# Query, key and odd-head scores read in PSUM in a local-attention kernel

### What does this kernel compute?

```python
def _layer(x, wqkv, qs, ksc, wo, lg, lb, w1, b1, w2, b2):
    h = shift_token(x)
    q, k, v = split(h @ wqkv, 3)              # into 8 heads of 64
    q, k = l2norm(q) * qs, l2norm(k) * ksc
    q, k = rotary_xpos(q, k)                  # x * cos + rotate_half(x) * sin, scaled
    o = local_attention(q, k, v)              # softmax over a window of 64 and the one before
    x = x + o @ wo
    h = (shift_token(x) - mu) / sqrt(var + 1e-05) * lg + lb
    a, g = split(h @ w1 + b1, 2)
    return x + (a * gelu(g)) @ w2 + b2
```

### What was edited?

ScalarE no longer copies k and q to SBUF: VectorE multiplies by the cosine and sine tables straight from their PSUM banks. The clamp of the sums of squares moves from VectorE to GpSimd. For the odd heads VectorE takes the negated maximum alone, and ScalarE takes the exponential of the scores in PSUM with it as bias, one instruction for each of four heads; the even heads keep the subtraction. The rotated q and k have two buffers, and so have the shifted tokens, which are filled in steps 1 and 2 of the sequence before. Banks are shared out anew: the transposed q and k go to the two banks of the product with V, the transposed output shares the bank of v, and the feed-forward pieces use three banks in place of one, in slots named A, B, C.

```diff
-        hT_parts = [sb(f"f_hT_part{i}", [P, T], F32R) for i in range(2)]
+        hT_parts = [sb(f"f_hT_part{i}", [P, 2, T], F32R) for i in range(2)]
-        by_cos = sb("f_by_cos", [P, 2 * 512])
+        rot = sb("f_rot", [P, 2, 2 * 512])
-        less = sb("f_less", [P, 8, P])
+        less = sb("f_less", [P, 4, P])
-        ps0, ps1, ps2, psF, psE, psO, psU, psW = (ps(f"f_bank{i}") for i in range(8))
+        psK, psQ, psV_oT, psF, psE, psO, psU, psW = (ps(f"f_bank{i}") for i in range(8))
+        f_bank = {name: psF for name in names}
+        f_bank.update(wo=psK, rstd=psK, g1=psK, a1=psK, g2=psQ, a2=psQ, out=psF)
+        slots = {(2, "C"): [("wo", 1)], (3, "A"): [("centre", 1)], (3, "B"): [("var", 1)],
+                 (3, "C"): [("rstd", 1), ("out", 2)], (0, "B"): [("g0", 2)], (0, "C"): [("g1", 2), ("g2", 2)],
+                 (1, "B"): [("a0", 2)], (1, "C"): [("a1", 2), ("a2", 2)], (2, "A"): [("y", 2)]}
 # TensorE, one step
-  k, v, q projected; slot 1; transposes of q, k (ps0, ps1); transposes of probs; slot 2;
-  transposes of o (ps2); product with V; slot 3; masks and scores; slot 4
+  v, k projected; slot A; q projected; transposes of o (psV_oT); slot B; transposes of q, k (psU, psW);
+  transposes of probs; slot C; product with V; masks and scores
                         for e in range(2):
                             has(pe, pt_done, G, 2 * u + e + 1)
+                            if b1:
+                                has(pe, (tq_done, tk_done)[e], b1[0], b1[1] + 1)
 # ScalarE
-                            act.activation(qk[:, half_of, :], bank[:, :], ACT.Copy).then_inc(qk_done[0], 1)
                             act.activation(sq[:, half_of, :], bank[:, :], ACT.Square).then_inc(sq_done[0], 1)
-                            act.activation(probs[:, h, :], less[:, h, :], ACT.Exp).then_inc(probs_done[0], 1)
+                        if e == 0:
+                            ex = act.activation(probs[:, 0:4, :], less[:, :, :], ACT.Exp)
+                        else:
+                            for p in range(4):
+                                ex = act.activation(probs[:, 4 + p, :], psS[1][:, p * P:(p + 1) * P], ACT.Exp,
+                                                    bias=top[:, 4 + p:5 + p])
+  one step: v copied, k squared, A, exp even, q squared, exp odd, oT, qT, PT even, kT, PT odd, (next tokens), B, C
 # GpSimd
-                            pool.tensor_tensor(qk_n[:, part], by_cos[:, part], by_sin[:, part],
+                            pool.tensor_tensor(rot[:, u % 2, part], rot[:, u % 2, part], by_sin[:, part],
+                        pool.tensor_scalar(ssq_c[:, :], ssq[:, :], 1e-24, None, ALU.max).then_inc(clamp_done[0], 1)
 # VectorE
-                        x = qk[:, i, :].rearrange("p (h d) -> p h d", d=DH)
+                        x = bank[:, :].rearrange("p (h d) -> p h d", d=DH)
-                        dve.tensor_scalar(ssq_c[:, :], ssq[:, :], 1e-24, None, ALU.max).then_inc(ssq_done[0], 1)
-                            dve.tensor_reduce(top[:, h], scores, AX.X, ALU.max).then_inc(top_done[0], 1)
-                            dve.tensor_tensor(less[:, h, :], scores, top[:, h].unsqueeze(2).broadcast_to([P, 4, P]),
-                                              ALU.subtract).then_inc(less_done[0], 1)
+                            dve.tensor_reduce(top[:, h], scores, AX.X, ALU.max, negate=(e == 1)).then_inc(top_done[0], 1)
+                            if e == 0:
+                                dve.tensor_tensor(less[:, :, :], scores, top[:, h].unsqueeze(2).broadcast_to([P, 4, P]),
+                                                  ALU.subtract).then_inc(less_done[0], 1)
```

More of the change, by code:

```diff
@@ L918, in has @@
             eng.wait_ge(c[0], (l * NB + s + 1) * c[1] + (c[1] if k is None else k))
[L920 to L925, removed]
-        def f_wait(eng, name, G):
-            has(eng, f_full, G, names.index(name) + 1)
-            return psF
+        def f_wait(eng, name, G):
+            if name == "out":
+                has(eng, out_full, G)
+            else:
+                has(eng, f_full, G, names.index(name) + 1)
+            return f_bank[name]
         def place(l, n):
@@ L1030, in product, with half @@
                 return mm
-            def half(name, G):
-                bank = f_bank(pe, name, G)
+            def half(name, G, now):
+                bank = f_bank[name]
+                if now and bank is psK:
+                    has(pe, sin_done, now[0], 2 * now[1] + 1)
+                elif now and bank is psQ:
+                    has(pe, sin_done, now[0], 2 * now[1] + 2)
                 if name == "wo":
                     has(pe, ot_done, G)
-                    pe.wait_ge(b1_done, 2 * (G[0] + 1))
+                    has(pe, hid_done, G, -1)
                     for p in range(4):
@@ L1042, in half @@
                     has(pe, h2_done, G)
+                    has(pe, y_done, G, 0)
+                    pe.wait_ge(b1_done, 2 * (G[0] + 1))
                     mm = pe.matmul(bank[:, :], centring, h2T[:, :], start=True, stop=True)
@@ L1056, in half @@
                     if G[0] < DEPTH - 1:
-                        pe.sem_inc(f_full[0], 1)
+                        pe.sem_inc(out_full[0], 1)
                         return
+                    has(pe, y_done, G)
                     for t in range(NT):
@@ L1068, in half @@
                     has(pe, h2n_rest_done, G)
+                    if name[0] == "a":
+                        has(pe, gelu_done, G, int(name[1]) + 1)
                     if name == "g0":
+                        has(pe, out_done, G, 0)
                         pe.wait_ge(w1s_done, 3 * (G[0] + 1))
@@ L1075, in half, with body, slot, project @@
                     mm = product(bank[0:r, :], lambda a: w1s_parts[a][:, G[0], at:at + r], lambda b: h2n_parts[b][:, :])
-                mm.then_inc(f_full[0], 1)
-            def body(l, s):
+                mm.then_inc(out_full[0] if name == "out" else f_full[0], 1)
+            def body(l, s, odd):
+                two, one = seq_back(l, s, 2), seq_back(l, s, 1)
                 for t in range(NT):
                     now, b1, b2, b3 = (tile_back(l, s, t, k) for k in range(4))
+                    def slot(at):
+                        f_slot(l, s, t, at, lambda name, G: half(name, G, now))
+                    def project(out, at):
+                        return product(out, lambda a: hT_parts[a][:, odd, t * P:(t + 1) * P],
+                                       lambda b: wqkv_parts[b][:, l, at:at + 512])
                     if now:
@@ L1086, in body @@
                             pe.wait_ge(wqkv_done, 2 * (G[0] + 1))
[L1088 to L1096, removed]
@@ L1097, in body @@
[L1097 to L1102 removed]
+                        has(pe, v_done, G, u)
+                        has(pe, ot_done, G, u - 3)
+                        project(psV_oT[:, :], 1024).then_inc(v_full[0], 1)
@@ new lines, in body @@
+                        has(pe, sin_done, G, 2 * u - 1)
+                        if u == 0 and two:
+                            has(pe, h2n_done, two)
+                        elif u == 1 and two:
+                            has(pe, gelu_done, two, 2)
+                        elif u == 2 and two:
+                            has(pe, hid_done, two, 2)
+                        elif u == 3 and one:
+                            has(pe, x2_done, one)
+                        project(psK[:, :], 512).then_inc(k_full[0], 1)
@@ new lines, in body @@
+                    slot("A")
+                    if now:
+                        G, u = now
+                        has(pe, sin_done, G, 2 * u)
+                        if u == 1 and two:
+                            has(pe, gelu_done, two, 3)
+                        elif u == 2 and two:
+                            has(pe, hid_done, two, 3)
+                        project(psQ[:, :], 0).then_inc(q_full[0], 1)
+                    if b3:
+                        G, u = b3
+                        has(pe, o_done, G, 2 * u + 2)
+                        if now:
+                            has(pe, v_done, G, u + 4)
+                        else:
+                            has(pe, ot_done, G, u)
+                        for p in range(4):
+                            mm = pe.transpose(psV_oT[:, p * P:(p + 1) * P], o_tok[:, p * P:(p + 1) * P], ident)
+                        mm.then_inc(ot_full[0], 1)
@@ L1103, in body @@
+                    slot("B")
                     if b1:
@@ L1106, in body @@
                         has(pe, unit_done, G, u + 1)
[L1107 to L1118, removed]
+                        if b3:
+                            has(pe, o_done, b3[0], 2 * b3[1] + 2)
+                        for half_of, bank, full in ((0, psU, tq_full), (1, psW, tk_full)):
+                            for p in range(4):
+                                at = half_of * 512 + p * P
```

(81 more changed lines are left out.)

141 lines of the change are left out of this document (61 added, 80 removed).

### What did one profiled run look like?

How to read it: one execution, slowest core, us unless ns; L and a number is a source line. 1 busy time by engine, 2 the same in 40 slices (tenths; PEclk the granted TensorE clock), 3 DMA queues, 4 the chain that set the end, 5 groups by cost and what they waited for, 6 DMA issues and landing times.

```text
span 1153.2 us, 30701 instructions
## 1 busy us (share of the span) xinstructions
PE 995.0 (86%) x10976; PEld 715.3 (62%) x10976; DVE 908.0 (79%) x1676; ACT 756.0 (66%) x1347; POOL 616.2 (53%) x440
## 2 busy tenths in 40 slices
PE   5988988998956678998988989989889899898866
PEld 2665666576644566666666666666666666676632
DVE  3577777767656989898898898988988989889731
ACT  4677667756714667677677686776776867767531
POOL 1432453244335765766666667666666676767500
PEclk9999999989986999999999999999999999999995
DMA  3300000000002010010110010101110101011000
GB/s 111 108 5 5 3 1 3 3 2 2 5 18 82 22 22 20 15 28 14 23 26 15 18 24 16 30 15 25 29 25 18 32 23 28 23 32 26 18 10 9
DMA packets 20941, 26.95 MB, mean 23 GB/s; under 512 B 3276, under 2 KB 13068, under 8 KB 20492
## 3 DMA queue, kind: packets, MB, share of 16 engines
q1 hardware_dynamic: 20876, 26.08, 9.0%
HBM read 8.28 MB, written 2.10 MB: 9 GB/s over the span
## 4 chain that ended last, share of the span: by engine, by line
PE 25%; DVE 17%; issue 15%; ACT 10%; POOL 2%; DVEq 1%; ACTq 0%; POOLq 0%
PE f_bank L1029 8%; PE f_bank L1039 5%; DVE f_by_cos L1460 3%; DVE f_ssq L1469 2%; PE f_bank L1125 2%; PE f_bank L1171 2%; DVE f_top L1508 2%; ACT f_probs L1269 2%; ACT L1269 1%; ACT L1241 1%; PE f_bank L1149 1%; ACT f_V_here L1262 1%; DVE f_by_sin L1465 1%; DVE f_by_sin L1464 1%; DVE f_o_tok L1495 1%
## 5 line engine op out<-in xcount | busy, mean ns | idle before, releaser
L1336 POOL TENSOR_TENSOR f_qk_n<-f_by_cos,f_by_sin 128x512 f32<-128x512 f32 x128 | 163.2, 1275 | 231.3 <-DVE f_by_sin L1465 183.3
L602 POOL TENSOR_SCALAR_AFFINE_SELECT m_AG<-m_AG 128x512 f32<-128x512 f32 x128 | 96.8, 779 | 179.7 <-DVE m_AG L764 179.7
L1340 POOL TENSOR_TENSOR f_rnorm<-f_ssq_c,f_half_neg 128x16 f32<-128x16 f32 x64 | 186.7, 2918 | 6.9
L1029 PE MATMUL f_bank<-f_wqkv_part,f_hT_part 128*128 128x512 f32 x576 | 152.1, 410 | 26.6 <-DVE f_hT_part L1382 23.8
L1460 DVE TENSOR_TENSOR f_by_cos<-f_qk,f_cos_t 128x512 f32<-128x512 f32 x128 | 133.4, 1042 | 12.8 <-ACT f_qk L1254 11.7
L1029 PEld LDWEIGHTS f_bank<-f_wqkv_part,f_hT_part 128*128 128x128 f32 x576 | 107.1, 193 | 58.1 <-issue 26.4
L1254 ACT ACTIVATE f_qk<-f_bank 128x512 f32<-128x512 f32 x128 | 76.1, 595 | 77.8 <-PE f_bank L1029 76.1
L764 DVE TENSOR_TENSOR m_AG<-m_G,m_decay 128x512 f32<-128x512 f32 x128 | 82.4, 685 | 56.2 <-PE m_G L432 42.5
L1344 POOL TENSOR_TENSOR f_qk_n<-f_qk_n,f_rnorm 128x1024 f32<-128x1024 f32 x64 | 121.9, 1905 | 6.9 <-POOL f_rnorm L1340 0.4
L1029 PE MATMUL f_bank<-f_h2n_part,f_w1s_part 128*128 128x512 f32 (+1 forms) x288 | 94.1, 437 | 22.6 <-ACT f_hid L1241 18.2
L1508 DVE TENSOR_REDUCE f_top<-f_bank 128x4 f32<-128x512 f32 x128 | 87.6, 684 | 28.1 <-PE f_bank L1171 27.6
(11 more groups left out here) (163 smaller groups left out, 2318.3 us busy)
## 6 DMA issues: line engine op xcount, KB each, us to landing
f_V_prev<-f_V_here SPq DMA_DIRECT2D x112, 130.0 KB, 2.2
f_w<-wf SPq DMA_DIRECT2D x2, 1557.0 KB, 6.9
X<-x SPq DMA_DIRECT2D x8, 256.0 KB, 2.9
out<-X SPq DMA_DIRECT2D x8, 256.0 KB, 2.3
m_w_whole<-wm SPq DMA_DIRECT2D x1, 1096.0 KB, 7.1
const<-consts SPq DMA_DIRECT2D x1, 816.0 KB, 4.9
m_of_i<-m_cum_parts SPq DMA_DIRECT2D x48, 8.0 KB
m_of_j<-m_cum_parts SPq DMA_DIRECT2D x48, 8.0 KB
```

Of the source, the lines that this page charges most:

```text
L602: pool.affine_select(ag, ag, pattern=[[0, NT], [1, P]], compare_op=ALU.is_ge, fill=0.0, base=0, channel_multiplier=-1).then_inc(causal_don ...
L1029: mm = pe.matmul(out, stationary(a), moving(b), start=(i == 0), stop=(i == 2))
L1336: pool.tensor_tensor(qk_n[:, part], by_cos[:, part], by_sin[:, part], ALU.add).then_inc(rot_done[0], 1)
L1340: pool.tensor_tensor(rnorm[:, :], ssq_c[:, :], half_neg[:, :], ALU.pow).then_inc(rnorm_done[0], 1)
```

### How long did it take before?

| what | value |
|---|---|
| median of three runs | 1152.8 us |
| the profiled execution's own time | 1154.97 us |
| its span in the trace | 1153.2 us |
| mean granted TensorE clock | 0.959 |
| PE (TensorE matmul) busy | 995.0 us, 86% |
| DVE (VectorE) busy | 908.0 us, 79% |
| ACT (ScalarE) busy | 756.0 us, 66% |
| POOL (GpSimd) busy | 616.2 us, 53% |
| chain of waits that ended last | PE 25%, DVE 17%, issue 15%, ACT 10%, POOL 2% |

### Faster or slower?

New time over old: 0.942, so faster.

The changed kernel takes 1085.8 us (1085.18 to 1087.03), where the kernel before takes 1152.7 us in the same session: a ratio of 0.942 (0.9405 to 0.9438), 66.8 us less. The profiled execution spans 1084.1 us.

What follows compares the result with a forecast made beforehand. TensorE and VectorE together were taken to bound the layers, with TensorE's 10.6 us of an 11.5 us step as floor: at most 58 us less, to 1095 us. Keeping about two thirds, 40 us, gave 1112 us, range 1088 to 1138 us.

Steps and rivals of the forecast that it cites:

- two engines bound the layers together: In the layers at full clock, TensorE was busy 92% of the time and VectorE 88 to 90%, in an 11.5 us step.
- VectorE's saving of 2.1 us a tile: In each step, one subtraction (0.69 us), the clamp (0.82) and cheaper cosine products (0.59) leave VectorE, to about 8.1 us.
- the gain lies in the 64 steps alone: In the layers' 64 tiles, at most 0.9 us a step, 58 us in all, of which 40 us was kept.
- TensorE's busy time as a floor, 10.6 us a step, 1095 us in all: In the layers' steps, TensorE's own work does not shrink, so a step falls at most 0.9 us from 11.5.
- Keeping two thirds of the idle time: Over the 64 tiles, about two thirds of the 58 us of TensorE's idle time is gained, 40 us.
- The token buffer's 27 us: At each sequence's start, the second token buffer removes a 1.7 us stop, 27 us over 16, sure to come.
- The counter-case: Product with V waits for transposed-score copies and qT, kT: step 12.1 us, 38 us more, 1191 us; slower had chance 0.08.
- the forecast's bound of 2.5: On ScalarE, four short exponentials at a full-width pass each would add 1.9 us a step, against 1.2 us saved.

### Why was the prediction wrong?

The forecast was 1112 us, 40 us faster; the kernel became 66.8 us faster, 1085.8 us. The side was right and the size was not.

**The main cause.** The layers' 64 tiles, four to a sequence, are one step of the loop each, and the gain lies in two stretches with different causes. Between TensorE's first projection of the layers and its last the time fell by 47.3 us, from 727.3 to 680.0. In the end behind the last projection, where the feed-forward part of the last two sequences is finished, it fell by 19.1 us, from 74.9 to 55.8. Some 2.7 us lie ahead of both.

The end is shorter because the feed-forward part has three PSUM banks in place of one. Every kernel with three banks took 55.7 to 60.2 us for it, every kernel with one 74.5 to 78.4 us, in the old order and in the new: with one bank put back in the changed kernel, its pieces spread out, it was 74.5 us.

Between the projections two parts brought nearly all, on top of a third that brought little by itself. With the new order, the new sharing of PSUM banks and the second buffer of the rotated q and k alone, the kernel took 1129.4 us against 1152.2, but 17.6 us of this gain are the end's and only 3.3 lie between the projections, no more than executions of one kernel differ by. The lighter load of VectorE and ScalarE on top brought 22.5 us there (1108.0 us in all), the second token buffer with its early fill another 21.5 us (1085.8 us). On the old order what was tried of these two made the kernel slower: with the clamp and half of the subtractions taken off VectorE, 2.7 us of its work a sequence, it took 1163.0 us, 10.5 us slower, and with the two token buffers 1186.6 us, 34.4 us slower, of which some 7 belong to the longer loop body. Within the new order, taking the second buffer of the rotated q and k away alone cost 26.7 us, and putting the feed-forward part back in one bank cost 196 us even with its pieces spread out.

Three things stay open. Order and banks weren't tried apart. The full relief, with the cosine products from PSUM and without ScalarE's copies, wasn't tried on the old order. And how much of the 22.5 us is VectorE's is known in part: with 1.3 us a tile of VectorE's work put back in the changed kernel it took 1096.3 us, 10.5 us more, and ScalarE's copies weren't tried by themselves.

**That two engines bound the layers together** was half right. Both were about 90% busy, but neither was the limit by itself: of a sequence's 46.0 us TensorE stood idle for 4.0, in stops for tokens (1.6 us), for the gelu that held the one feed-forward bank (1.1), for the exponential (0.5) and for the layer's sum (0.5). The chain changed engine every microsecond or so. After the change TensorE stops for 1.1 us a sequence.

**VectorE's saving of 2.1 us a tile** was nearly right in its terms. The cosine product fell from 985 to 691 ns and the subtraction was 692 ns. By busy time VectorE saved 1.8 us a tile (41.3 less 34.2, over four), as the early token fill now meets GpSimd and one of its pieces takes 1.7 us. The forecast saw in it, with the token buffer, the source of the whole gain; 1.3 us a tile put back cost only 10.5 us.

**That the gain lies in the 64 steps alone** is the step that put the result outside the range. The sum was at most 0.9 us a step for 64 tiles, two thirds of it kept, and nothing for what follows the last projection. The steps gave 47.3 us, 0.74 us each, near the 40 of the forecast: by themselves they would have made the kernel 1105 us (1152.7 less 47.3), within the range. The end, which had no term, gave 19.1 us more, and the start 2.7. The trace before held the sign of it: in the last 74.9 us TensorE stood idle for 25 at a granted clock of 0.78, where after the change it is idle for 16 of 55.8 us at 0.94. The rows of full clock, 92% busy, that the floor was taken from say nothing of that stretch.

**TensorE's busy time as a floor, 10.6 us a step, 1095 us in all,** was wrong in all because of the end, and nearly right for the steps. Over all of them a step takes 10.6 us (680.0 over 64), in an undisturbed sequence 10.5 (42.14 over four), so there the kernel ran just below it. The busy time of the same 440 matmul records fell from 42.0 to 41.0 us a sequence, while weight loading stayed at 31.0 us. The end of each matmul is modelled, and the union of their spans seems to hold part of the stops: over the kernels tried, at full clock, it was 41.0 us a sequence with 1.1 us of idle time, 41.7 with 3.0, 42.1 with 4.8 and 42.4 with 5.0. That reading fits the rows, and no run took it apart. The Trainium skill, on the page "Perfetto Trace Analysis" under "Identifying the Most-Contended Engine", calls matmul busy time a poor measure of how near TensorE is to its best and names the share of useful arithmetic and the busy share of weight loads in its place. The traces agree on the weight loads, which kept their 31.0 us: 67% of a sequence before and 74% now.

**Keeping two thirds of the idle time** was too low for an undisturbed sequence and near for the mean. By the waits nearly three quarters of TensorE's idle time went (4.0 to 1.1 us), and 1.0 us of its busy time on top: 3.9 us a sequence where 2.5 had been forecast. With the two slow sequences counted it is 3.0 us (47.3 over 16).

**The token buffer's 27 us** was near the measured 22.1, but for a different reason. On the changed kernel it is worth 2.5 us a sequence, more than the 1.7 us stop, and the loop over pairs, which it needs, gives some 14 us back. Why it is worth more than the stop wasn't tested.

**The counter-case, that the product with V queues behind ScalarE's four copies,** didn't occur. TensorE waited 0.2 us a sequence for it. Feed-forward pieces stand before the product in every step, which fits; it wasn't tested by itself. ScalarE's four short exponentials took 1.1 us together, under the forecast's bound of 2.5, and its busy time fell from 33.2 to 31.5 us a sequence.

### What carries over to other kernels?

Where several engines each show about 90% busy and the chain of waits changes engine at every step, look for single buffers and for who comes first in each engine's order. Here lightening one engine, or buffering one hand-over, made the old kernel slower, while both paid in the new order. Change order and buffers together, then take work away, and measure each on top of the rest. Cut the trace into stretches before you price a change: a mean step says nothing of the end of a pipelined kernel, where the steps no longer cover the waits, and over a quarter of the gain lay there. Don't take TensorE's busy time as an exact floor where TensorE stops often: here it shrank by 2% when the stops went.

### What did the runs show of the hardware?

**A longer loop body cost about 7 us at the jump back.** The loop over pairs of sequences jumps back once in each layer, and there the changed kernel has its two sequences of 49.0 and 49.3 us. Windows at the jump in the second layer (length, then busy us of TensorE's matmuls, its weight loads, VectorE, ScalarE and GpSimd, the granted clock, the DMA share and GB/s):

```profile
859.00:861.00 2.00, 0.59 (x24) 0.35 (x16) 1.97 (x4) 0.00 (x0) 1.86 (x2) 1.00 0.50 139
861.00:863.00 2.00, 0.00 (x0) 0.00 (x0) 0.78 (x2) 0.00 (x0) 1.38 (x1) 0.79 0.00 0
863.00:865.00 2.00, 1.51 (x4) 1.22 (x5) 0.00 (x0) 0.00 (x0) 0.00 (x0) 0.50 0.04 8
865.00:867.00 2.00, 2.00 (x6) 1.59 (x5) 0.00 (x0) 1.05 (x2) 0.00 (x0) 0.50 0.00 0
867.00:869.00 2.00, 2.00 (x8) 1.63 (x7) 1.73 (x4) 1.92 (x7) 0.29 (x1) 0.51 0.60 133
869.00:871.00 2.00, 2.00 (x18) 1.87 (x18) 2.00 (x5) 1.59 (x5) 2.00 (x2) 1.00 0.00 0
```

TensorE stood for 3.9 us with nothing in the profile to release it. The granted clock then was 0.50, its lower level of 1.2 GHz, until about 869 us, and the other engines ran out of work. The kernels with the paired loop read 74 to 76 packets on the instruction queue, those with the unpaired loop 41, and none of these has such a slow sequence in mid-run. The cost depends on the kernel: some 6 us a jump with one buffer for the rotated q and k, some 3.5 us in the old order with two token buffers. That the instructions are read anew at the jump fits this and wasn't tested by itself. The Trainium skill ("Advanced Engine Details and Errata", section "ISA Cache") gives each sequencer an instruction cache of 32 KB, 128 KB on TensorE, in lines of 256 instructions. By that rule a body that outgrows it would be read again at each jump; the traces agree in where the stop stands.

**VectorE and GpSimd slow each other in SBUF.** Two pairs of instructions, before and after the change (start, us, what):

```profile
714.01 1.26 POOL L1336 TENSOR_TENSOR f_qk_n<-f_by_cos,f_by_sin 128x512 f32<-128x512 f32 x1
714.12 1.18 DVE L1482 TENSOR_SCALAR f_ssq_c<-f_ssq 128x16 f32<-128x16 f32 x1
```

```profile
716.29 1.64 POOL L1362 TENSOR_TENSOR f_rot<-f_rot,f_by_sin 128x512 f32<-128x512 f32 x1 [2.00 <-DVE f_by_sin L1493]
716.82 1.67 DVE L1412 TENSOR_TENSOR f_hT_part<-XT,f_hT_part 64x511 fp32r<-64x511 f32 x1
```

The clamp of 16 values ends 0.03 us behind GpSimd's sum, 1.18 us long here and 817 ns on average. In the changed kernel with the clamp back on VectorE it took 176 ns: there, too, it ends 0.03 us behind a sum, but starts late in it. One piece of the token fill took 688 ns before and 1669 after, where it meets GpSimd's sum, which takes 1.64 us with it and 1.28 without. The cosine product with both operands in SBUF took 686 ns where GpSimd did nothing and 985 on average, and 691 from PSUM beside the same sums. The Trainium skill ("SBUF — State Buffer", section "SBUF: two separate sides") says that the two share a port pair as an exclusive lock. A VectorE instruction needs it in a two-port mode, or with two SBUF inputs while GpSimd reads SBUF. The traces agree for the clamp, which ends with the sum; the piece of the token fill and the sum beside it are both longer, so there the rows show slowing on both sides and not one full wait.
